# Where two groups of loads stand in SyncE's transfer queue: a fused attention and mixture-of-experts kernel

## The chip, the core and the metric

The kernel runs on one core of a Trainium2 chip. A core has five engines, each of which works through its own list of instructions in order: TensorE (PE) multiplies matrices, VectorE (DVE), ScalarE (ACT) and GpSimd (POOL) do the elementwise work, and SyncE (SP) here does nothing but wait for semaphores and issue DMA transfers. The metric is the device time of one execution in microseconds, lower is better. Times are given as the median of several runs; the profile is one execution.

## What is computed

The reference is one transformer layer over 32 batches of 256 tokens with 128 features: a modulated layer norm, attention with 16 heads of 8 dimensions, a residual, a second layer norm, and a mixture of 8 experts of which each token takes its top two. The attention logits have two parts. One is the usual product of queries and keys. The other is an incidence of "lines": each token yields two lines of six numbers per head, and their product, decayed with the distance of the tokens, is added.

```python
std_logits = jnp.einsum('bhqd,bhkd->bhqk', q, k) * scale
...
write_lines = exterior(w1, w2)
read_lines = exterior(r1, r2)
J_write = jnp.einsum('bthi,ij->bthj', write_lines, _J6)
incidence = jnp.einsum('bqhp,bkhp->bhqk', read_lines, J_write)
weights = decays[:, None, None] ** diffs_pos[None] * past[None].astype(x.dtype)
bias = incidence * weights[None] * bias_scale[None, :, None, None]
logits = std_logits + bias
attn = jax.nn.softmax(logits, axis=-1)
```

## The kernel before

The program has three stages: a setup, the attention (one iteration per batch, software-pipelined over several batches), and the experts. The change is in the attention, on SyncE alone.

**Slots.** The loop variable of the attention is `b`. Each iteration has eight slots, `p` = 0 to 7, one for each pair of heads. In a slot TensorE does, in this order, `scores(b, p)`, `incidences(b, p + 1)` (in slot 7 that is `incidences(b + 1, 0)`), a small job, `prescores` (the row maxima of batch b + 1 are worked out ahead; slot 0 still does pair 7 of b, slot p does pair p - 1 of b + 1), and further small jobs from the table `JOBS`. All of it is in one fixed order, so a wait in front of one of them holds up everything behind it.

**What goes through memory.** The products need keys and queries with heads side by side, in another layout than the one in which they are made. So they are split into bf16 parts, stored to a buffer in device memory (`kq_rows`, three of them in rotation, one per batch), and loaded back:
- `store_dims(jb)` stores the query and key parts of batch jb in six transfers. It waits for `dim_low`, which GpSimd gives at line 1298, in slot 7.
- `store_lines(jb)` stores the line parts in twelve transfers. It waits for `line_low`, which GpSimd gives at line 1269, in slot 3.
- `load_rows(jb, par, half)` loads the rows for half of the heads into `KT` and `QF` (shown as `queries`) in four transfers. `prescores` waits for them.
- `load_lines(jb, half)` loads the raw lines for half of the heads into `KI` and `QI` in four transfers of 72 KB each, two for each quarter of the heads. It waits until the lines of jb are stored and until `incidences` has read the half before. There is one `KI` and one `QI`. `incidences(jb, 0)` waits for the first two transfers of half 0, and `incidences(jb, 4)`, in slot 3, for the first two of half 1.
- `load_peaks(jb, par, half)` loads the negated row maxima, one transfer. It waits for `peakT`, which ScalarE makes at line 1128 (slot 2 for half 1, slot 6 for half 0). `scores(jb, 0)` and `scores(jb, 4)` wait for it.

All of these are issued from SyncE's queue, in the order of `body`. SyncE stands at a wait until it is met, and everything behind it waits too. The issuing of one transfer itself takes SyncE 0.3 to 0.7 us.

Of the kernel before, what the change touches and what calls it, by code (L numbers as in the profile page):

```python
# [87 lines left out]
def live(batch):  # L88
    return not isinstance(batch, int) or 0 <= batch < NB
# [356 lines left out]
def attend(nc, whole, stack, sb, sem, signal, v):  # L446
# [6 lines left out]
    with stack.enter_context(ExitStack()):  # L453
# [177 lines left out]
        with nc.Block() as block:  # L631
            @block.sync
            def _(sp):
                def hold(signal, batch, k=None):

                    wait(sp, signal, batch, k)
                    settle(sp, sp_settled)
# [12 lines left out]
                def store_dims(jb):  # L650

                    for quarter in range(4):
                        hold(rows_loaded[quarter], jb - 3)
                    hold(dim_low, jb)
                    for kq in range(2):
                        spread(slots(jb, kq, "dims"), dim_part[:, :, kq], kq, dims_stored.sem)

                def store_lines(jb):

                    for quarter in range(4):  # L660
                        hold(rows_loaded[quarter], jb - 3)
                        hold(lines_loaded[quarter], jb - 3)
                    hold(line_low, jb)
                    for kq in range(2):
                        half = slice(kq * P, kq * P + P)
                        spread(slots(jb, kq, "raw"), line_part[:, :, kq * T:(kq + 1) * T], kq, lines_stored.sem)
                        spread(slots(jb, kq, "decayed")[:, :, half], line_part[:, :, 2 * T + kq * P:2 * T + (kq + 1) * P], kq, lines_stored.sem)

                def load_rows(jb, par, half):

                    hold(dims_stored, jb)
                    hold(lines_stored, jb)
                    hold(sc_ready, jb - 2, 4 * half + 4)
                    hold(pre_ready, jb - 1, 4 * half + 1)
                    for quarter in (2 * half, 2 * half + 1):
                        heads = slice(4 * quarter, 4 * quarter + 4)
                        done = rows_loaded[quarter].sem
                        sp.dma_start(KT[par][0:RAW0, heads, :], kq_rows[jb % 3][0, 0:RAW0, heads, :]).then_inc(done, 16)
                        sp.dma_start(QF[par][0:RAW0, heads, :], kq_rows[jb % 3][1, 0:RAW0, heads, :]).then_inc(done, 16)

                def load_lines(jb, half):

                    hold(lines_stored, jb)
                    hold(inc_ready, jb - 1, 4 * half + 4)
                    for quarter in (2 * half, 2 * half + 1):
                        heads = slice(4 * quarter, 4 * quarter + 4)
                        done = lines_loaded[quarter].sem
                        sp.dma_start(KI[MR:INC, heads, :], kq_rows[jb % 3][0, RAW0:TOP, heads, :]).then_inc(done, 16)
                        sp.dma_start(QI[MR:INC, heads, :], kq_rows[jb % 3][1, RAW0:TOP, heads, :]).then_inc(done, 16)

                def load_peaks(jb, par, half):

                    hold(used[f"max{half}"], jb)
                    sp.dma_start(QF[par][RAW0:RAW0 + 3, 8 * half:8 * half + 8, :], peakT[half][:]).then_inc(peak_loaded[half].sem, 16)

                def body(b, par):
                    if live(b):
                        load_peaks(b, par, 1)
                    if live(b + 1):
                        load_rows(b + 1, 1 - par, 1)  # L700
                        load_lines(b + 1, 0)
                    if live(b + 2):
                        store_lines(b + 2)
                    if live(b + 1):
                        load_peaks(b + 1, 1 - par, 0)
                        load_lines(b + 1, 1)
                    if live(b + 2):
                        load_rows(b + 2, par, 0)
                    if live(b + 3):
                        store_dims(b + 3)  # L710
# [6 lines left out]
                sp.wait_ge(v["zeros_stored"], 16 * 6)  # L717
                sp.wait_ge(init, 1)
                iterations(sp, body)
                sp.dma_start(xg[E * CAP:XROWS, :].rearrange("(n p) d -> p n d", p=P), pads[:, 8:16, :]).then_inc(padded, 16)  # L720
                sp.wait_ge(pads_known, 1)
# [951 lines left out]
```

## Time and profile before

| | us |
|---|---|
| median of 3 runs (lowest, highest) | 1117.04 (1114.69, 1119.19) |
| the profiled execution | 1114.69 |
| its span, first to last instruction | 1113.0 |
| TensorE busy | 939.3 (84%) |
| GpSimd busy | 809.5 (73%) |
| VectorE busy | 769.6 (69%) |
| ScalarE busy | 723.4 (65%) |
| mean granted clock of TensorE | 0.961 of full speed |

The attention's loop runs from about 90 to 830 us of the span; in front of it is the setup, behind it the experts. In the table "busy" leaves out SyncE, whose issuing is not counted. In the timelines `SPq` is SyncE's queue; a row gives the start of an instruction in us from the span's start, how long it took, its line, and what it writes and reads; `x12` means that twelve in a row are merged. Buffer numbers are left out of names, and the queries buffer `QF` is called `queries`. The TensorE clock has two levels, 2.4 GHz (1.00 in the rows) and 1.2 GHz (0.50).

### The profile page before, as it was taken

The numbers are of one execution on the slowest core, as the hardware profiler recorded it, in microseconds if no ns is written. First come the engines' busy times: TensorE is split into PE (matmuls) and PEld (weight loads), VectorE is DVE, ScalarE is ACT, GpSimd is POOL, SyncE is SP. The second block draws the span as 40 slices with busy tenths as digits, with TensorE's granted clock in tenths as the row PEclk, the third lists the DMA queues.
The fourth block names the chain that finished last, engine by engine and source line by source line (L and its number), as shares of the span: only waits on it lengthen the run. The fifth ranks groups of instructions, "written<-read, shape, count | busy, mean of one in ns | idle before, by whom it ended". The sixth has DMA issues, their size and how long they took to land. (4 is left out here: it accounts for less than half of the span.)

```text
span 1113.0 us, 31465 instructions
## 1 busy us (share of the span) xinstructions
PE 939.3 (84%) x9473; PEld 743.2 (67%) x9473; DVE 769.6 (69%) x2061; ACT 723.4 (65%) x1612; POOL 809.5 (73%) x1351
## 2 busy tenths in 40 slices
PE   2447899898998998998999989888972899999966
PEld 2325677776776777776777777676652688888852
DVE  6566678787787777788687777767756466655536
ACT  3345778877788778788787887877562455555520
POOL 6365678888888888888888888887345366666644
PEclk9999999999999999999899999999995899999989
DMA  8345565655666556565556565665511353333339
GB/s 220 114 138 165 156 187 160 183 159 163 182 170 182 162 156 178 164 184 170 162 163 179 161 180 165 173 176 148 152 49 48 80 168 90 92 92 92 87 140 347
DMA packets 229731, 170.78 MB, mean 153 GB/s; under 512 B 65536, under 2 KB 191808, under 8 KB 229440
## 3 DMA queue, kind: packets, MB, share of 16 engines
q1 hardware_dynamic: 214736, 143.23, 45.5%
q0 software_dynamic: 8448, 17.45, 4.9%
q10 hardware_dynamic: 6384, 8.09, 2.1%
q8 instruction: 83, 1.36, 0.5%
q14 instruction: 80, 0.66, 0.2%
HBM read 90.81 MB, written 77.07 MB: 151 GB/s over the span
## 5 line engine op out<-in xcount | busy, mean ns | idle before, releaser
L926 DVE TENSOR_REDUCE peak<-pre 128x6 f32<-128x768 f32 x256 | 244.5, 955 | 118.2 <-PE pre L766 114.6
L1157 ACT ACTIVATE PT<-sc 128x768 f32<-128x768 f32 x256 | 205.0, 801 | 42.0 <-PE sc L753 39.6
L957 DVE TENSOR_TENSOR sc<-sc,decay 128x512 f32<-128x512 f32 x256 | 177.7, 694 | 37.0 <-PE sc L736 33.6
L1643 POOL DMA_INDIRECT yab<-y_out,xt x136 | 131.5, 967 | 82.8 <-issue 63.3
L1365 POOL DMA_INDIRECT xg<-stage,slot_i x128 | 131.0, 1024 | 60.7 <-issue 27.1
L766 PE MATMUL pre<-causal,identb 128*128 128x256 bf16 x512 | 144.8, 283 | 0.0
L765 PE MATMUL pre<-KT,queries 84*128 84x256 bf16 x512 | 143.7, 281 | 0.0
L764 PE MATMUL pre<-KT,queries 84*128 84x128 bf16 x512 | 116.3, 227 | 18.4 <-DMA queries<-kq_rows 8.6
L750 PE MATMUL sc<-queries,KT 87*128 87x128 bf16 x512 | 101.3, 223 | 20.5 <-DMA queries<-peakT 10.1
L1597 DVE TENSOR_TENSOR hid<-silu,up 128x256 f32<-128x256 f32 x136 | 57.3, 421 | 82.3 <-ACT silu L1551 82.3
L1551 ACT ACTIVATE silu<-up 128x256 f32<-128x256 f32 x136 | 52.4, 385 | 88.6 <-PE up L1487 87.3
L736 PE MATMUL sc<-QI,KI 100*128 100x128 bf16 x1024 | 102.7, 224 | 0.0
L753 PE MATMUL sc<-queries,KT 87*128 87x128 bf16 x512 | 101.0, 222 | 0.0
L752 PE MATMUL sc<-queries,KT 87*128 87x128 bf16 x512 | 100.8, 222 | 0.0
L764 PEld LDWEIGHTS pre<-KT,queries 84*128 84x128 bf16 x512 | 52.5, 103 | 49.9 <-issue 17.1
L1503 PE MATMUL y<-w,hidT 128*128 x544 | 83.1, 275 | 0.1
L780 PE MATMUL pv<-PT,VP 128*32 128x256 f32 x1024 | 82.6, 394 | 0.0
L587 POOL TENSOR_TENSOR outer<-lines 128x256 f32<-128x256 f32 x116 | 80.7, 726 | 0.0
L750 PEld LDWEIGHTS sc<-queries,KT 87*128 87x128 bf16 x512 | 52.2, 102 | 40.9 <-issue 31.6
L1503 PEld LDWEIGHTS y<-w,hidT 128*128 128x128 f32 x544 | 71.4, 191 | 0.3 <-issue 0.3
L736 PEld LDWEIGHTS sc<-QI,KI 100*128 100x128 bf16 x1024 | 71.1, 100 | 0.1
L1485 PE MATMUL up<-queries,x_hi 128*128 x136 | 66.0, 485 | 0.0
(276 smaller groups left out, 2725.8 us busy)
## 6 DMA issues: line engine op xcount, KB each, us to landing
KT<-kq_rows SPq DMA_DIRECT2D x128, 168.0 KB
queries<-kq_rows SPq DMA_DIRECT2D x128, 168.0 KB
kq_rows<-dim_part SPq DMA_DIRECT2D x64, 192.0 KB, 2.4
kq_rows<-line_part SPq DMA_DIRECT2D x64, 144.0 KB
KI<-kq_rows SPq DMA_DIRECT2D x128, 72.0 KB
QI<-kq_rows SPq DMA_DIRECT2D x128, 72.0 KB
xt<-xg SPq DMA_DIRECT2D x136, 65.0 KB, 1.9
kq_rows<-dim_part SPq DMA_DIRECT2D x64, 128.0 KB, 2.3
```

What stands on the lines that cost most here:

```text
L736: last = nc.tensor.matmul(seeded(p)[:, n, t, :], KI[0:INC, h, blk], QI[0:INC, h, blk], start=n == 0 and t == 0, stop=True, skip_group_chec ...
L750: nc.tensor.matmul(seeded(p)[:, n, 0, :], KT[par][0:top, h, first], QF[par][0:top, h, first], start=False, stop=True, skip_group_check=True)
L753: last = nc.tensor.matmul(seeded(p)[:, n, 1, :], KT[par][0:top, h, second], QF[par][0:top, h, second], start=False, stop=True, skip_group_ ...
L764: nc.tensor.matmul(pre[:, n, 0:P], QF[par][0:RAW0, h, 0:P], KT[par][0:RAW0, h, 0:P], start=True, stop=False)
L765: nc.tensor.matmul(pre[:, n, P:3 * P], QF[par][0:RAW0, h, P:T], KT[par][0:RAW0, h, :], start=False, stop=False)
L766: last = nc.tensor.matmul(diagonal(pre, n), identb[:], causal[:].unsqueeze(1).broadcast_to([P, 2, P]), start=False, stop=True)
L926: nc.vector.reduce_max(peak[half][:, i:i + 2, 0:3], pre[:, :, 0:3 * P].rearrange("p n (g k) -> p n g k", g=3), AX.X)\
L957: nc.vector.tensor_tensor(seeded(p), seeded(p), decay[:, 2 * p:2 * p + 2, :].unsqueeze(2).broadcast_to([P, 2, NT, P]), ALU.mult).then_inc( ...
L1157: nc.scalar.activation(PT[p % 4][:], sc[:, window], ACT.Exp).then_inc(exped.sem, 1)
L1365: nc.gpsimd.indirect_dma_start(xg[0:E * CAP, :], bass.IndirectOffsetOnAxis(slot_i[:, t, k:k + 1], 0), stage[par][:, t, k, :], None).then_i ...
L1503: last = nc.tensor.matmul(y[r % 2][:, 0:D], hidT[r % 2][:, m * P:(m + 1) * P], w3[:, span(e, 1), m, :].rearrange("p e d -> p (e d)"), star ...
L1643: nc.gpsimd.indirect_dma_start(yab, bass.IndirectOffsetOnAxis(xt[r][:, D:D + 1].bitcast(i32), 0), y_out[r % 8][:], None).then_inc(y_sent[r ...
```

## The change

In `body` of SyncE's program `load_lines(b + 1, 0)` moves from before `store_lines(b + 2)` to behind it. `load_lines(b + 1, 1)`, which stood behind `load_peaks(b + 1, 1 - par, 0)`, moves to the start of the next iteration, where it is `load_lines(b, 1)`: it comes behind `load_rows(b + 2, par, 0)` and `store_dims(b + 3)` of its old iteration, and in front of `load_peaks(b, par, 1)`. The transfers, their sizes and their waits stay the same, and the other four engines' instructions are the same in the same order.

```diff
 def body(b, par):
     if live(b):
+        load_lines(b, 1)
         load_peaks(b, par, 1)
     if live(b + 1):
         load_rows(b + 1, 1 - par, 1)
-        load_lines(b + 1, 0)
     if live(b + 2):
         store_lines(b + 2)
     if live(b + 1):
+        load_lines(b + 1, 0)
         load_peaks(b + 1, 1 - par, 0)
-        load_lines(b + 1, 1)
     if live(b + 2):
         load_rows(b + 2, par, 0)
     if live(b + 3):
         store_dims(b + 3)
```

SyncE's queue at the place where the first half of the lines is loaded, in an early batch. `KT` and `queries` are targets of `load_rows`, `KI` and `QI` of `load_lines`, `kq_rows0<-line_part` is the first of the twelve transfers of `store_lines`. Before:

```order
L679 DMA queries<-kq_rows2 84x1024
L688 DMA KI<-kq_rows2 36x1024 [waits lines_stored,inc_ready]
L689 DMA QI<-kq_rows2 36x1024
L688 DMA KI<-kq_rows2 36x1024
L689 DMA QI<-kq_rows2 36x1024
L648 DMA kq_rows0<-line_part 96x3x256 [waits rows_loaded0,lines_loaded0,rows_loaded1,lines_loaded1,rows_loaded2,lines_loaded2,rows_loaded3,lines_loaded3,line_low]
```

And now, at the end of the same twelve stores (the first row is their last transfer):

```order
L648 DMA kq_rows0<-line_part 96x128
L688 DMA KI<-kq_rows2 36x1024 [waits lines_stored,inc_ready]
L689 DMA QI<-kq_rows2 36x1024
L688 DMA KI<-kq_rows2 36x1024
L689 DMA QI<-kq_rows2 36x1024
L694 DMA queries<-peakT0 3x8x256 [waits used_max0]
L678 DMA KT1<-kq_rows0 84x1024 [waits dims_stored,lines_stored,sc_ready,pre_ready]
```

The four loads stood in front of the stores and of the stores' wait for `line_low`; they now stand behind all twelve stores and in front of the peaks of half 0.

The second half of the lines, on the same queue. Before, it followed the peaks of half 0:

```order
L694 DMA queries<-peakT0 3x8x256 [waits used_max0]
L688 DMA KI<-kq_rows2 36x1024 [waits lines_stored,inc_ready]
L689 DMA QI<-kq_rows2 36x1024
L688 DMA KI<-kq_rows2 36x1024
L689 DMA QI<-kq_rows2 36x1024
L678 DMA KT1<-kq_rows0 84x1024 [waits dims_stored,lines_stored,sc_ready,pre_ready]
```

Now it follows the last of the six transfers of `store_dims`. (The wait that the row of `peakT1` names is the semaphore of the peaks of half 1; it has the number of one of the setup, `gates_ok`.)

```order
L648 DMA kq_rows1<-dim_part 128x256
L688 DMA KI<-kq_rows2 36x1024 [waits lines_stored,inc_ready]
L689 DMA QI<-kq_rows2 36x1024
L688 DMA KI<-kq_rows2 36x1024
L689 DMA QI<-kq_rows2 36x1024
L694 DMA queries<-peakT1 3x8x256 [waits gates_ok]
L678 DMA KT1<-kq_rows0 84x1024 [waits dims_stored,lines_stored,sc_ready,pre_ready]
```

The rows of half 0 (`KT1<-kq_rows0`, four transfers) and the six stores of the dims no longer have these four loads in front of them; the peaks and the rows of half 1 now have.

## Rows read from the trace of the kernel before

**Rows 1.** Part 1 of the page: busy us (share of the span), instructions.
```profile
PE 939.3 (84%) x9473; PEld 743.2 (67%) x9473; DVE 769.6 (69%) x2061; ACT 723.4 (65%) x1612; POOL 809.5 (73%) x1351
```

**Rows 2.** Waits of TensorE: line <- releaser: us in total, times, longest.
```profile
PE sc L750 <- DMA queries<-peakT: 10.1, 11, 1.7
...
PE pre L764 <- DMA queries<-kq_rows: 8.6, 9, 2.1
```

**Rows 3.** Waits of SyncE's own queue, 100 to 800 us, same columns.
```profile
SPq L57 <- ACT peakT L1128: 63.7, 35, 5.0
SPq L57 <- POOL dim_part L1298: 21.0, 21, 2.6
```

**Rows 4.** Timeline of SyncE, 499 to 530 us: start, duration, line, names, count.
```profile
499.16 5.81 SPq L648 DMA_DIRECT2D kq_rows<-line_part  x12
...
506.42 0.31 SPq L688 DMA_DIRECT2D KI<-kq_rows  x1
...
507.73 0.37 SPq L689 DMA_DIRECT2D QI<-kq_rows  x1
508.43 0.31 SPq L678 DMA_DIRECT2D KT<-kq_rows  x1
...
512.23 3.03 SPq L648 DMA_DIRECT2D kq_rows<-dim_part  x6
516.80 0.72 SPq L694 DMA_DIRECT2D queries<-peakT  x1
...
519.11 0.39 SPq L679 DMA_DIRECT2D queries<-kq_rows  x1
...
521.05 0.37 SPq L689 DMA_DIRECT2D QI<-kq_rows  x1
522.08 7.03 SPq L648 DMA_DIRECT2D kq_rows<-line_part  x12
529.23 0.73 SPq L694 DMA_DIRECT2D queries<-peakT  x1
```

**Rows 5.** Timeline of TensorE, one batch and the last: first matmuls of incidences.
```profile
505.26 0.39 PE L736 MATMUL sc<-QI,KI 100*128 100x128 bf16 x4
...
516.87 0.39 PE L736 MATMUL sc<-QI,KI 100*128 100x128 bf16 x4
...
528.20 0.39 PE L736 MATMUL sc<-QI,KI 100*128 100x128 bf16 x4
...
808.34 0.39 PE L736 MATMUL sc<-QI,KI 100*128 100x128 bf16 x4
```

**Rows 6.** Line L736: duration ns min/median/max, first and last start.
```profile
L736 PE MATMUL sc<-QI,KI x1024: 217/218/314, 92.0 to 824.2; 100*128 100x128 bf16 x171
```

**Rows 7.** Timelines of GpSimd and ScalarE: what SyncE waits for.
```profile
510.97 1.16 POOL L1298 TENSOR_TENSOR dim_part<-dim_rest,dim_part 128x512 bf16<-128x512 f32 x1
...
519.93 1.66 POOL L1269 TENSOR_TENSOR line_part<-line_rest,line_part 96x768 bf16<-96x768 f32 x1
...
516.33 0.37 ACT L1128 ACTIVATE peakT<-bank 24x256 bf16<-24x256 f32 x1 [0.41 <-PE bank L823]
```

**Rows 8.** Store line L648, and all transfers of kq_rows: issue to landing.
```profile
L648 SPq DMA_DIRECT2D kq_rows<-line_part x384: 326/457/1920, 60.7 to 788.9; - x192
...
DMA to landing us min/median/max: 1.7/2.5/8.5
```

**Rows 9.** Stretches: busy us per engine, TensorE clock, DMA share, GB/s.
```profile
374.97:381.80 6.83, 6.57 (x89) 5.00 (x87) 5.56 (x12) 5.54 (x13) 6.75 (x12) 1.00 0.43 131
385.30:392.10 6.80, 6.80 (x45) 5.07 (x46) 3.43 (x11) 2.90 (x5) 6.00 (x9) 0.50 0.44 121
453.55:456.96 3.41, 2.23 (x28) 1.85 (x26) 2.82 (x8) 3.33 (x8) 2.29 (x7) 1.00 0.78 203
457.00:460.40 3.40, 3.40 (x28) 2.59 (x26) 2.10 (x6) 2.08 (x5) 2.88 (x6) 0.50 0.50 126
91.80:808.30 716.50, 649.86 (x7648) 508.67 (x7647) 542.49 (x1275) 553.09 (x1097) 588.06 (x1085) 0.98 0.59 168
```

## The prediction, made before the changed kernel was run

> **What bounds the kernel now.** I read the busy shares first. TensorE leads with 84% of the span [rows 1], and over the attention it is busy 649.9 of 716.5 us, with GpSimd at 588.1 [rows 9]. So TensorE sets the pace there and GpSimd is the nearest other engine. The 31 steps from the first incidences of batch 0 (92.0 us [rows 6]) to those of batch 31 (808.34 [rows 5]) take 716.3 us, 23.1 us a batch. Next I read what TensorE waits for: of transfers only the peaks (10.1 us in 11 waits) and the rows (8.6 us in 9) [rows 2]. The lines, which this change moves, are in no wait: they land in time now.
>
> Then SyncE's own queue. It is not busy in the profile's sense, but it has little room. It waits only for peakT (63.7 us in 35 waits) and for dim_low (21.0 us in 21) [rows 3], together about 85 us of the 700 that the view covers, 2.8 us a batch. Nearly all of the other 20 us of a batch go into issuing. So the order of this queue is a schedule, and I follow one batch, 18, whose rows are undisturbed: TensorE comes to its incidences at 505.26, to its slot 3 at 516.87, and to the first incidences of batch 19, the next of the chain, at 528.20 [rows 5], a step of 22.94 us.
>
> **The change part by part.** Nothing is added or removed, so there is no direct cost. What counts is which wait or issue each load now stands behind.
>
> Lines, half 0. They were issued before the stores and now come behind all twelve. In batch 18's iteration the stores run from 522.08 to 529.11 [rows 4], and TensorE wants these lines at 528.20. So even with the old times they would be issued after they are wanted. The stores do start earlier, as four loads no longer stand in front. How much earlier has two bounds. The queue gives one: the rows of half 1 end at 519.50, the waits in front of the stores took 0.66 us (521.42 to 522.08), so 520.2 at the earliest before what comes next. The other is line_low, ready at 519.93 + 1.66 = 521.59 [rows 4, 7].
>
> Lines, half 1. They now follow the stores of the dims. Those wait for dim_low, ready at 510.97 + 1.16 = 512.13 [rows 7], and run from 512.23 to 515.26. That row hangs on GpSimd's slot 7, behind work that TensorE's slot 7 feeds, so I keep its distance of 6.9 us from the incidences. Four line loads took 506.42 to 508.10, 1.7 us, and 0.33 us passed between groups of loads [rows 4]. So they would be issued from 515.6 to 517.3. TensorE wants the first two in slot 3, at 516.87 [rows 5], and they land at about 518.6 (landing: below). That is a new wait of 1.7 us. The peaks of half 1 come after them at 517.5, 0.7 us later than the 516.80 of before.
>
> Now the chain from there, on SyncE alone. Peaks and rows of half 1 took 516.80 to 519.50, 2.7 us, so they end at 520.2. With 0.66 us of waits the stores could start at 520.9; by line_low of before at 521.7. I take 521.3, as GpSimd gets more room when TensorE is slower. The stores took 5.81 us in one iteration and 7.03 in the next [rows 4]; I take 6.4, and they end at 527.7. (Twelve at the median of 0.457 us would be 5.5 us without the gaps between them [rows 8].) The first two line loads need 0.5 us until the second is issued and 2.5 us, the median from issue to landing of this buffer's transfers [rows 8], until it has landed: 530.7. TensorE stands at 528.2, so it waits 2.5 us there. The wait of slot 3 is not added to this. It falls between the peaks and slot 7, a stretch in which SyncE is the longer way, so it only takes from the 2.5.
>
> The step becomes 530.7 - 505.26 = 25.4 us against 23.1 in the mean, 2.3 us more, over 31 steps 71 us. The low end of this term: stores from 520.9, 5.81 us long, landing at the shortest 1.7 us; the lines are there at 520.9 + 5.8 + 0.5 + 1.7 = 528.9, a step of 23.6, 16 us in all. The high end: 521.7 + 7.0 + 0.5 + 4.0 = 533.2, a step of 27.9, 150 us; the 4.0 is my choice between the median and the longest 8.5 us [rows 8], which cannot be the rule.
>
> What gets better is inside this sum. The rows of half 0 and the peaks of half 0 had waits of 8.6 and 10.1 us in all [rows 2]. The rows follow the end of the stores by some 3 us as they do now, and TensorE comes later, so both waits should go, but a step set by SyncE gives no time back for them.
>
> The clock. TensorE's granted clock is 0.98 in the attention, with short stretches at 0.50, such as 385.30 to 392.10 and 457.00 to 460.40 [rows 9]. Just before the second, from 453.55 to 456.96, TensorE was busy 2.23 of 3.41 us with 28 matmuls, while elsewhere it runs at about 90%. This light stretch lies in slots 5 to 7, in front of the place where I expect the new wait. So with 2.5 us of idling put directly behind the light work I expect the clock to fall in nearly every batch, not in six of them. Price: 45 matmuls ran in 6.80 us at 0.50, 89 in 6.83 at 1.00 [rows 9], so a low stretch costs about half its length, 1.7 or 3.4 us. I take 2.5 us for one, and 2.0 us as the mean over batches, as part of it falls where TensorE waits for SyncE anyway. Six falls are in the step of before already, 6 x 2.5 / 31 = 0.5. That leaves 1.5 us a batch, 47 us. Ends: 0 (no more falls than now) and 3.4 - 0.5 = 2.9 us a batch, 90 us.
>
> The Trainium skill ("TensorE: Matmul & The Clock Gate", section "Why this matters for your kernels") warns of throughput drops for idle gaps longer than the one that I expect here. By that rule taken alone the clock would stay up and the time would be that of the first rival below. The trace speaks against it: in the stretch before the fall no such gap exists, only thin work.
>
> Sum: 71 + 47 = 118 us on the profiled execution's own 1114.7 gives 1233. That execution is the fastest of the three, 2.3 us under the median, so a median would be 1233 to 1235, and I say 1234.
>
> **Rivals.**
> 1. The wait comes but the clock does not fall more often than now. For it: the wait is split in two, 1.7 us in slot 3 and the rest in slot 7, and dense work is between them. Against it: the falls of now come after a stretch with far less idling. Time: 1114.7 + 71 = 1186.
> 2. Both are dearer. The loads now stand right behind twelve and six stores and share the transfer engines with them, so landing takes 4 us, and low stretches are long. Time: (27.9 - 23.1) x 31 = 149 for the step and some 20 for the clock, since most of it then falls into the wait: 1284.
> 3. Not slower. The queue freed in front of the stores lets them start early enough, and the lines still land in time; then the waits for rows and peaks are gained, 8.6 + 10.1 = 18.7 us, and the time is 1096. It decides at one point: the stores of batch 18 must end by 528.2 - 3.0 = 525.2. Their earliest start of 520.9 and their shorter length of 5.81 give 526.7, so this needs 1.5 us from somewhere in each batch, and the half 1 lines must be in time as well.
> 4. The move has no effect, as something else holds the loads: they also wait for inc_ready. For half 0 that is incidences of slot 2, met long before. The time would be 1117. Nothing in the rows supports it.
>
> **How the numbers follow.** The forecast (a wait for lines in nearly every batch and more clock falls, 1205 to 1260) has a chance of 0.60, rival 1 0.22, rival 2 0.13, rival 3 0.03, rival 4 0.02. The range of 8 in 10 is 1174 to 1268: it takes in most of rival 1 (a step term a little under 71) and stops below rival 2. A difference under 0.5% is what a measurement of this kernel can just not tell from none. Faster by more than that: 0.03; within: 0.02; slower: 0.95.
>
> **What would show it.** In the changed profile TensorE must have a wait ended by the DMA of QI or KI at L736, about once a batch, of 1 to 3 us, in slot 7, and perhaps a second in slot 3. The waits for queries<-kq_rows and queries<-peakT must be near zero. SyncE's queue must wait for peakT less than the 63.7 us of now, and the lines of half 0 must be issued within 0.2 us of the last store. The step must be 25 to 28 us. The granted clock over the attention must be clearly below 0.98; if it is not, rival 1 holds. If no wait at L736 appears, the chain is wrong as a whole. The stores of the lines should start 15.6 to 16.4 us after the step's first incidences; if they start more than 1 us outside of that, line_low or the peaks move differently than I took them.

## The result, and the profile after

The changed kernel takes 1223.9 us (median of 4 runs, 1220.9 to 1229.6) against 1118.1 before (4 runs). The ratio is 1.0945 with a 95% interval of 1.088 to 1.101. The forecast was 1234 with a range of 1174 to 1268. The profiled execution of the changed kernel took 1230.0 us, 6 us more than the median, so what is read from it stands a little high.

The time is lost in the attention alone. Below are stretches of the changed kernel: busy us of PE, PEld, DVE, ACT and POOL, then TensorE's clock, the DMA share and GB/s. The first is the attention's 31 steps (it answers the last row of [rows 9]), the second the rest of the program; then one step at full clock, the end of another step, and the low stretch behind it.

```profile
91.39:922.07 830.68, 696.88 (x7648) 532.27 (x7646) 546.33 (x1275) 551.96 (x1097) 588.91 (x1085) 0.92 0.50 145
922.07:1228.30 306.23, 256.13 (x1690) 209.18 (x1687) 169.25 (x553) 138.20 (x458) 170.93 (x190) 0.90 0.39 117
...
769.20:794.50 25.30, 21.14 (x251) 16.39 (x251) 18.29 (x43) 18.40 (x37) 20.22 (x37) 1.00 0.55 157
...
518.20:521.70 3.50, 1.91 (x24) 1.34 (x20) 2.46 (x10) 2.67 (x5) 3.02 (x6) 1.00 0.61 152
521.70:528.50 6.80, 5.58 (x38) 4.11 (x39) 2.30 (x6) 0.38 (x1) 3.51 (x5) 0.50 0.45 140
```

The 31 steps take 830.7 us, not 716.4: 26.8 us each, not 23.1. DVE, ACT and POOL did the same number of instructions in nearly the same busy time (they differ by 1 to 4 us). PE's busy time rose by 47 us at the same number of matmuls, which is the clock: 0.92 in place of 0.98.

The waits of TensorE over the whole program (total us, times, longest) show where the rest went. They answer [rows 2].

```profile
PE sc L736 <- DMA QI<-kq_rows: 95.6, 49, 3.9
...
PE bank L830 <- ACT h2T L1139: 10.2, 21, 0.7
...
PE pre L764 <- DMA queries<-kq_rows: 2.2, 3, 1.6
...
PE sc L750 <- DMA queries<-peakT: 0.2, 1, 0.2
```

The lines, which were in no wait before, now hold TensorE for 95.6 us. The waits for rows and peaks have gone (8.6 to 2.2 us, 10.1 to 0.2), and the wait for h2T, of which the prediction said nothing, shrank from 26.7 us to 10.2. None of this was gained: these waits lie inside a step that the wait for the lines now ends.

SyncE's queue in that step at full clock, as a timeline. The rows answer [rows 4].

```profile
774.88 3.04 SPq L648 DMA_DIRECT2D kq_rows<-dim_part  x6
778.12 0.32 SPq L688 DMA_DIRECT2D KI<-kq_rows  x1
...
780.69 0.76 SPq L694 DMA_DIRECT2D queries<-peakT  x1
...
784.01 0.39 SPq L679 DMA_DIRECT2D queries<-kq_rows  x1
785.06 5.83 SPq L648 DMA_DIRECT2D kq_rows<-line_part  x12
791.07 0.31 SPq L688 DMA_DIRECT2D KI<-kq_rows  x1
791.41 0.38 SPq L689 DMA_DIRECT2D QI<-kq_rows  x1
```

And TensorE's incidences in the same step, with the idle time ahead of them in brackets (answering [rows 5]):

```profile
769.14 0.40 PE L736 MATMUL sc<-QI,KI 100*128 100x128 bf16 x4 [2.48 <-DMA QI<-kq_rows]
...
781.12 0.40 PE L736 MATMUL sc<-QI,KI 100*128 100x128 bf16 x4 [0.19 <-DMA QI<-kq_rows]
...
794.53 0.41 PE L736 MATMUL sc<-QI,KI 100*128 100x128 bf16 x4 [2.69 <-DMA QI<-kq_rows]
```

The step from 769.14 to 794.53 is 25.39 us. TensorE was ready for the next batch's incidences at 794.53 - 2.69 = 791.84, and at that moment SyncE had only just begun to issue the lines (791.07 and 791.41). They landed 3.1 us after the second issue began. The small wait of 0.19 us is the one in slot 3.

Apart from the last, shorter step it is the only one of the 31 at full clock throughout. The usual step has a fall of the clock near its start. An example is the step from 496.27 to 522.92, with a low clock from 497.8 to 501.2, just behind its first incidences. SyncE's queue in it, and TensorE's next incidences:

```profile
503.32 3.03 SPq L648 DMA_DIRECT2D kq_rows<-dim_part  x6
...
509.13 0.76 SPq L694 DMA_DIRECT2D queries<-peakT  x1
...
513.42 5.85 SPq L648 DMA_DIRECT2D kq_rows<-line_part  x12
...
522.92 0.61 PE L736 MATMUL sc<-QI,KI 100*128 100x128 bf16 x4 [2.81 <-DMA QI<-kq_rows]
```

The dims start 7.1 us into this step, the peaks of half 1 at 12.9 and the stores of the lines at 17.2, against 5.7, 11.6 and 15.9 in the step at full clock. So a low stretch makes TensorE's part of the loop longer, SyncE starts its own part later, and the next lines come later in turn: the step takes 26.65 us. Over the steps of batches 1 to 29 the stores start 17.2 us into the step in the median.

SyncE's own waits, 100 to 900 us (answering [rows 3], whose view ends at 800):

```profile
SPq L57 <- POOL dim_part L1298: 169.1, 29, 7.0
SPq L57 <- ACT peakT L1128: 18.0, 23, 2.6
SPq L57 <- POOL line_part L1269: 12.9, 19, 1.0
```

SyncE waits little for the peaks of half 1 now (18.0 us, 63.7 before), as the line loads in front of them use up that room. Its idle time sits in front of the dims: 169 us, 21 before. What holds dim_low back is TensorE's wait in slot 7: the chain over ScalarE (lines 1130, 1117, 1213) to GpSimd's line 1298 begins with a small job of TensorE behind it (ScalarE's line 1130 waits 113.8 us for that job, 15.4 before). So SyncE's queue is both idle, from the rows to the dims, and full, from the dims to the lines. That alone does not say that the dims set the step: in the step at full clock peakT was ready at 780.60 and the peaks were issued at 780.69, so the way over TensorE's slot 2 and ScalarE's peakT is just as long. The first experiment separates the two.

### The profile page after: what moved, and what is told of

It is laid out like the page before. It is cut to its first block and busy times, and to the rows that moved or that the text cites. A ratio compares the mean times of both kernels' runs of the same rounds, so it can differ in the third digit from the quotient of the medians.

```text
span 1228.3 us, 31465 instructions
## 1 busy us (share of the span) xinstructions
PE 989.3 (81%) x9473; PEld 768.3 (63%) x9473; DVE 773.1 (63%) x2061; ACT 722.4 (59%) x1612; POOL 810.2 (66%) x1351
## 5 line engine op out<-in xcount | busy, mean ns | idle before, releaser
L736 PE MATMUL sc<-QI,KI 100*128 100x128 bf16 x1024 | 103.7, 225 | 96.0 <-DMA QI<-kq_rows 95.6
L766 PE MATMUL pre<-causal,identb 128*128 128x256 bf16 x512 | 150.0, 293 | 0.0
L765 PE MATMUL pre<-KT,queries 84*128 84x256 bf16 x512 | 148.8, 291 | 0.0
L736 PEld LDWEIGHTS sc<-QI,KI 100*128 100x128 bf16 x1024 | 68.6, 100 | 105.8 <-DMA QI<-kq_rows 105.4
L764 PE MATMUL pre<-KT,queries 84*128 84x128 bf16 x512 | 119.3, 233 | 11.6 <-DVE peak L926 7.3
L1298 POOL TENSOR_TENSOR dim_part<-dim_rest,dim_part 128x512 bf16<-128x512 f32 x32 | 37.0, 1158 | 122.4 <-ACT dim_part L1213 122.4
L780 PE MATMUL pv<-PT,VP 128*32 128x256 f32 x1024 | 94.6, 446 | 0.0
L764 PEld LDWEIGHTS pre<-KT,queries 84*128 84x128 bf16 x512 | 54.6, 107 | 39.6 <-issue 16.7
L1130 ACT ACTIVATE x_all<-bank 128x256 f32<-128x256 f32 x32 | 12.3, 383 | 113.8 <-PE bank L845 113.8
L1117 ACT ACTIVATE line_val<-bank 96x512 f32<-96x512 f32 x32 | 19.0, 592 | 90.3 <-PE bank L812 90.3
```

Of the source, the lines that this page charges most:

```text
L736: last = nc.tensor.matmul(seeded(p)[:, n, t, :], KI[0:INC, h, blk], QI[0:INC, h, blk], start=n == 0 and t == 0, stop=True, skip_group_chec ...
L764: nc.tensor.matmul(pre[:, n, 0:P], QF[par][0:RAW0, h, 0:P], KT[par][0:RAW0, h, 0:P], start=True, stop=False)
L765: nc.tensor.matmul(pre[:, n, P:3 * P], QF[par][0:RAW0, h, P:T], KT[par][0:RAW0, h, :], start=False, stop=False)
L766: last = nc.tensor.matmul(diagonal(pre, n), identb[:], causal[:].unsqueeze(1).broadcast_to([P, 2, P]), start=False, stop=True)
```

## Experiments

Line numbers differ by a few between these kernels. "Falls" are low stretches of the TensorE clock in the 31 steps, counted in each trace: 6 before, 28 in the changed kernel. "Wait in slot 7" is the sum of TensorE's idle time in front of the first incidences over 30 batches: 0 before, 83.5 us in the changed kernel, 2.8 us each.

**The first half alone.**

```diff
-                        load_lines(b + 1, 0)
                     if live(b + 2):
                         store_lines(b + 2)
                     if live(b + 1):
+                        load_lines(b + 1, 0)
                         load_peaks(b + 1, 1 - par, 0)
                         load_lines(b + 1, 1)
```

> Only the first half of the lines moves behind the twelve stores; the second half stays where it was, between the peaks of half 0 and the rows. Theory A (the loss is SyncE's chain from the peaks of half 1 over the stores to the first lines, which the move of half 0 alone makes): the wait of TensorE at L736 in slot 7 stays at 2.8 us a batch (about 84 us in all), the clock falls about 28 times as in the changed kernel, the slot 3 wait of 0.4 us vanishes but gives nothing back, and the time is 1215 to 1230. Theory B (the second half's move makes a good part of the loss, by holding up the peaks of half 1 and by the wait in slot 3): 1120 to 1170.

1221.7 us (1220.0 to 1223.4), ratio 1.0958 (1.0901 to 1.1015): all of the loss. Falls 26, wait in slot 7 92.3 us, none in slot 3. The waits of TensorE, 85 to 930 us:

```profile
PE sc L738 <- DMA QI<-kq_rows: 92.3, 30, 3.6
PE bank L832 <- ACT h2T L1141: 20.2, 28, 1.0
```

Here each of the 30 waits is in front of slot 7's incidences. Theory A holds, theory B falls. In this kernel no line loads stand between the dims and the peaks of half 1, and SyncE's own waits, 85 to 930 us, are split:

```profile
SPq L57 <- POOL dim_part L1300: 100.0, 29, 5.2
SPq L57 <- ACT peakT L1130: 90.8, 33, 8.5
```

The peaks of half 1 are issued 13.1 us into the step in the median, as in the changed kernel, and now after a wait for peakT in nearly every step. So the loop that sets the step needs neither the dims nor the second half of the lines. It runs from TensorE's incidences to slot 2, to peakT, to SyncE's peaks and rows of half 1, the twelve stores and the first loads, and back to TensorE. In the changed kernel the way over the dims and the line loads takes the same time beside it.

**The second half alone.**

```diff
                     if live(b):
+                        load_lines(b, 1)
                         load_peaks(b, par, 1)
...
                         load_peaks(b + 1, 1 - par, 0)
-                        load_lines(b + 1, 1)
```

> Only the second half of the lines moves behind the stores of the dims. Theory A: no wait in slot 7; a wait of 1.3 to 1.9 us in slot 3 of each batch, as dim_low comes 6.9 us after the step's first incidences, the stores take 3.2, and the loads 3.1 until they have landed (13.3 against 11.6 us). It lies between dense work, so the clock falls no more often than before (6 times, at most 10). Step 24.0 to 24.8 us, time 1145 to 1165. Theory B: the loss is as large as that of both moves together, over 1190. A third view, that the slot 3 wait is hidden behind others as in the changed kernel: 1112 to 1125.

1121.0 us, ratio 1.0065 (1.0032 to 1.0098). Slower by 0.65%, not by 3 to 5%: theory A's size missed by far and the third view was right. The waits of TensorE in this kernel:

```profile
PE sc L738 <- DMA QI<-kq_rows: 27.6, 27, 3.0
PE sc L752 <- DMA queries<-peakT: 5.3, 8, 1.6
PE bank L832 <- ACT h2T L1141: 4.2, 9, 1.1
...
PE pre L766 <- DMA queries<-kq_rows: 2.4, 3, 2.0
```

Two things went otherwise. The wait in slot 3 is 1.0 us a batch, not 1.7, as dim_low came 6.3 us into the step in the median, not 6.9: GpSimd, it seems, had caught up a little. And the new 27.6 us took the place of others: h2T fell from 26.7 to 4.2, peaks from 10.1 to 5.3, rows from 8.6 to 2.4, together 33.5 us less. My reading is that a short wait in slot 3 lets the engines behind the other waits catch up; no run shows it by itself.

**The wait filled with work.** In the changed kernel, ahead of `incidences(b + 1, 0)` in slot 7:

```diff
+                def filler(b):
+                    if not live(b - 1):
+                        return
+                    was = before("res", b - 1)
+                    wait(pe, used[was[0]], was[1])
+                    B = bank[BANK["res"]]
+                    for _ in range(20):
+                        nc.tensor.matmul(B[:, 0:T], identb[:], causal[:].unsqueeze(1).broadcast_to([P, 2, P]), start=True, stop=True)
...
                        if p == 7 and live(b) and live(b + 1):
+                            filler(b)
                             incidences(b + 1, 0)
```

> The changed kernel, with 20 additional matmuls of 256 columns into the bank of the next small job, in front of the incidences of slot 7; their results are overwritten. They take some 2.2 us at full clock, in which TensorE waited. It shows what the clock costs by itself. Theory A (the falls come from the idle wait behind the light slots, and cost 1.9 us a batch): fewer than 10 falls in the attention, step 25.3 to 25.8 us, time 1175 to 1195. Rival (the falls come from something else, such as the wait of slot 3 or the thin work of slots 5 and 6): 25 falls or more, time 1220 to 1235. If TensorE's own work set the step, the fill would add its 2.2 us: over 1260.

1188.0 us (1181.6 to 1189.9), ratio 1.0639 (1.0574 to 1.0705). Falls 5, step 25.5 us. The stretch of its 31 steps, same columns as above:

```profile
91.38:882.42 791.04, 717.74 (x8247) 562.84 (x8246) 544.64 (x1281) 553.02 (x1098) 590.38 (x1087) 0.98 0.51 153
```

Six hundred matmuls more than the changed kernel, the same order in SyncE's queue, and 36 us less. The clock is back at 0.98, and the wait in slot 7 at 22.8 us. So this run splits the loss. By its ratio, about 71 us (64 to 79 by the interval, of some 1117) belong to the chain, and about 36 us (1223.9 less 1188.0; 34 by the two ratios) to the clock. With 23 falls fewer, that is 1.6 us a fall.

**Ten in place of twenty.** The same with half of the matmuls:

```diff
-                    for _ in range(20):
+                    for _ in range(10):
```

> The changed kernel with ten additional matmuls of 256 columns in front of the incidences of slot 7, where twenty left 5 falls of the clock and none left 28. They fill about 1.1 of the 2.8 us. Theory A (the falls follow the idle time of slot 7, with little effect under some 1.3 us, as the run with nine stores in front showed 9 falls at 1.25 us of wait): the remaining wait is 1.5 to 1.9 us, falls 6 to 20, time 1185 to 1208. Rival (only the length of the step and its order count, and the work in slot 7 does not matter): 28 falls and 1220 to 1228.

1191.4 us (1188.6 to 1205.5), ratio 1.0678 (1.0634 to 1.0721). The profiled execution was the slowest, 1205.5; it had 15 falls and 55.8 us of waiting in slot 7, 1.9 us a batch. The other four runs, at 1189 to 1198, had a higher mean clock than it (0.950 to 0.960 against 0.943). So the median runs may well have had fewer falls than 15. Within theory A's range, and half of the fill brings nearly all of the gain.

**Work added in slot 5 of the changed kernel**, six such matmuls in front of the jobs that follow `prescores`, none in slot 7:

```diff
                             prescores(pb, par if p < 1 else 1 - par, pp)
+                        if p == 5 and live(b) and live(b - 1):
+                            filler(b)
                         jobs(b, par, p, 1)
```

Here `filler` waits for `used["out"]` of b - 1 and writes that job's bank.

> The changed kernel with six additional matmuls of 256 columns in slot 5, none in slot 7. In the order of the kernel before these took the falls from 6 or 8 to 2. Theory A (the wait of 2.8 us in slot 7 is enough by itself): 18 to 28 falls, wait at L736 in slot 7 of 80 us or more, 1205 to 1228. Rival (the thin work of slots 5 and 6 starts the falls and the wait only adds to it): under 10 falls, 1180 to 1200.

1222.5 us (1216.1 to 1228.6), ratio 1.0968 (1.0902 to 1.1034), falls 28, wait in slot 7 84.7 us. In the 4 us ahead of the waits in slot 7 TensorE is now busy 97% of the time in the median, against 86% in the changed kernel. So the wait alone is enough for the falls; the thin work ahead of it is not needed.

**The first half between the stores.** The kernel before, with `store_lines` split so that six transfers stand ahead of `load_lines(b + 1, 0)` and six behind it:

```diff
-                        load_lines(b + 1, 0)
                     if live(b + 2):
-                        store_lines(b + 2)
+                        store_lines(b + 2, 0, 6)
+                    if live(b + 1):
+                        load_lines(b + 1, 0)
+                    if live(b + 2):
+                        store_lines(b + 2, 6, 12)
```

> As the kernel before, but the first half of the lines is issued after six of the twelve stores, not ahead of them and not behind them. Theory A (only the time until these loads land counts, 2.8 us too late behind twelve stores): six stores are 3.1 us, so the wait in slot 7 is 0 to 0.4 us, the clock falls 4 to 10 times and the time is 1112 to 1130, the same as before. Rival (any store in front of the loads makes them slow, for the traffic that they share): a wait of over 1 us a batch and over 1150.

1114.5 us, ratio 1.0019 (0.9979 to 1.0058), falls 3. The wait for the lines is 3.5 us in 8 times:

```profile
PE sc L759 <- DMA queries<-peakT: 15.8, 26, 1.7
...
PE sc L745 <- DMA QI<-kq_rows: 3.5, 8, 0.7
```

Stores in front of the loads cost nothing that the runs resolve as long as the loads land about in time. The waits for peaks and rows rose (10.1 to 15.8 us, 8.6 to 14.2), and that is not seen in the time either.

**Nine stores in front**, the same with 9 for 6:

```diff
-                        store_lines(b + 2, 0, 6)
+                        store_lines(b + 2, 0, 9)
                     if live(b + 1):
                         load_lines(b + 1, 0)
                     if live(b + 2):
-                        store_lines(b + 2, 6, 12)
+                        store_lines(b + 2, 9, 12)
```

> The first half of the lines is issued after nine of the twelve stores (after six it cost nothing, after twelve 2.8 us of wait in slot 7). Theory A (the wait grows by the time of the stores in front once the slack is used up, and the clock's falls come with the wait): three stores are 1.5 us, so the wait is 1.2 to 1.6 us a batch; the clock falls 10 to 25 times; step 24.5 to 25.7 us, time 1150 to 1190. Rival (the falls need the full wait of 2.8 us): at most 8 falls and 1145 to 1155.

1135.1 us (1130.9 to 1142.4), ratio 1.0190 (1.0139 to 1.0241). The wait in slot 7 is 37.5 us, 1.25 us a batch, within theory A's range, but there are only 9 falls and the time is under both ranges. The expectation added the new wait to the old step. The step of the profiled execution (1142.4 us, the slowest of the six) is 24.0 us, 0.9 more than before, as the waits for peaks and part of those for h2T went (18.3 us left of 26.7, and 1.7 of 10.1):

```profile
PE sc L745 <- DMA QI<-kq_rows: 37.4, 28, 2.5
PE bank L839 <- ACT h2T L1148: 18.3, 24, 1.2
...
PE sc L759 <- DMA queries<-peakT: 1.7, 2, 1.5
```

With six, nine and twelve stores in front the ratio is 1.002, 1.019 and 1.096. The last three stores cost far more than the three before them; between those two kernels the falls went from 9 to 26, and the step from 24.0 to 26.5 us.

**Three attempts at a faster order.** First, rows of half 0 ahead of the second half of the lines:

```diff
                         load_peaks(b + 1, 1 - par, 0)
-                        load_lines(b + 1, 1)
                     if live(b + 2):
                         load_rows(b + 2, par, 0)
+                    if live(b + 1):
+                        load_lines(b + 1, 1)
```

> An order that the readings suggest: as the kernel before, but the rows of half 0 are issued ahead of the second half of the lines, directly behind the peaks of half 0. The lines of half 1 have some 7 us of slack there. The wait for queries<-kq_rows (8.6 us, 9 times before) goes; the lines bring no wait. If time saved on TensorE stays saved: 1104 to 1111. If other waits take it up (peaks, h2T), as half 1's move alone showed in the other direction: 1111 to 1116.

1111.7 us (12 runs), ratio 0.9988 (0.9960 to 1.0017): no difference. In the attention (85 to 830 us) the rows' wait went from 6.5 to 0.2 us, as expected, but the wait for h2T rose from 26.7:

```profile
PE bank L832 <- ACT h2T L1141: 30.4, 28, 1.2
...
PE pre L766 <- DMA queries<-kq_rows: 0.2, 1, 0.2
```

Next, the peaks of half 0 after nine of the twelve stores as well:

```diff
-                        store_lines(b + 2)
+                        store_lines(b + 2, 0, 9)
                     if live(b + 1):
                         load_peaks(b + 1, 1 - par, 0)
                     if live(b + 2):
+                        store_lines(b + 2, 9, 12)
                         load_rows(b + 2, par, 0)
```

> As the run before, and the peaks of half 0 are issued after nine of the twelve line stores, not after all, so that they land 1.5 us earlier. Both waits (10.1 and 8.6 us before) go. Saved time stays saved: 1097 to 1105. Taken up by other waits, since GpSimd is near its limit: 1106 to 1114.

1113.4 us (12 runs), ratio 0.9977 (0.9942 to 1.0012): no difference either. Over the same stretch the peaks' wait fell to 3.2 us, but the rows', meant to stay at nothing, was 13.3, as three stores now stand between the peaks and the rows. The wait for h2T fell to 19.1.

Last, on top of both, the six matmuls in slot 5, where TensorE waits for h2T, with the same edit as in the run with slot 5 above.

> As the run before, and TensorE does six additional matmuls of 256 columns in slot 5, into a free bank, where it otherwise waits for h2T (1.2 us in many batches); the results are overwritten. Theory A on the clock (the falls start from the thin work and the wait of slots 5 to 7): the 6 falls of the attention become 0 or 1 and save 1.5 to 3 us each, 10 to 15 us: 1088 to 1100. If the falls of the kernel before have another cause: their number stays, and the time is that of the run before or up to 10 us more.

1108.7 us (1103.7 to 1113.1, 12 runs), ratio 0.9963 (0.9933 to 0.9993). It is the fastest kernel here, by 0.4%, too little for the expected 1088 to 1100. The falls went to 2, from 7 in the run before it, but removing them brought little: 23 of its 31 steps are 22.9 to 23.2 us long. In the kernel before, the steps with a fall were 24.1 to 24.9 us, and in two of six cases the next one was only 22.3, so part of it was caught up. What holds these steps at 22.9 us was not settled. GpSimd, busy 587 of 707 us and with the most work after TensorE, is a candidate, no more.

## Why the prediction was right, and where it was not

**Lines, half 0, behind twelve stores: right, with its size.** The clean step is 25.39 us against 25.4 worked out. The prediction had the stores begin at 15.6 to 16.4 us into the step and TensorE wait 2.5 us; they began at 785.06 - 769.14 = 15.9, and it waited 2.69. The chain's term was 71 us. The run with the filled wait, which takes most of the falls away and leaves the chain, is about 71 us slower than the kernel before. The first half alone makes the whole loss.

That the step agrees to a hundredth is luck, as its parts do not. In this step the peaks of half 1 came 0.7 us earlier than worked out (11.55 us in, not 12.2), peaks and rows took 3.7 us and not 2.7, the stores 5.83 and not 6.4, and the landing 3.1 and not 2.5. Over the steps of the filled kernel the medians are nearer: stores from 15.6 us in, 6.6 us long, landing 2.7 us after the second issue, step 25.6. So the mechanism and the size hold to some 0.3 us a step, not better. One reading of the prediction was too strong as well: "nearly all of the other 20 us" of SyncE went into issuing. Over the stretch of [rows 3] the issues add up to 16.7 us a batch; the rest are small gaps between them.

**Lines, half 1: mis-sized.** The step with "a new wait of 1.7 us" in slot 3 failed in size: it is 12.5 us in all, 0.4 a batch, and 1.0 a batch where this half is moved alone. It kept the distance of dim_low at 6.9 us, while GpSimd, given any slack, catches up (6.3 in that experiment; in the clean step the dims begin 774.88 - 769.14 = 5.7 us in). In the other steps the dims come late (7.3 us in, in the median), but the low clock behind slot 7 makes TensorE late for slot 3 as well (13.8 us in, with the wait, against 11.8 before), so that the lines are nearly there. That this wait would not add to the sum was right. The peaks of half 1 were put 0.7 us late. They were not: in the clean step they were issued 11.55 us in, at once when peakT was ready, and before the change 11.54.

**The clock: right in kind, price too high.** Twenty-eight falls in 31 steps; the prediction had nearly every batch. A fall was put at 2.5 us, of which 2.0 would count, and 1.5 us a batch net, 47 us. The filled wait gives 36 us, 1.2 a batch, 1.6 us for each fall that it took away. TensorE's busy time did rise by 47 us, so part of it must lie where TensorE waits anyway: from 521.70 to 528.50 TensorE was busy 5.58 of 6.80 us. The prediction added the clock to a step whose start of the stores stayed at 15.6 to 16.4 us. They start at 17.2 us in the median and at 18.9 at the latest, in some steps more than the 1 us outside that the prediction allowed, because the fall delays peakT and with it SyncE. The clock's cost comes through the chain and not beside it. That the clock falls was argued from a stretch of thin work before [rows 9]. The filled wait shows that the idle time is the cause, and the fill in slot 5 that the thin work is not needed. The Trainium skill ("TensorE: Matmul & The Clock Gate", section "Why this matters for your kernels") warns of idle gaps that are longer than most of these. Here the shorter ones were enough: of the 30 waits in slot 7, 19 were 1.7 to 3.0 us long, and a fall began within 4.5 us of the start of 17 of them. (The longest wait in front of L736 is 3.9 us, the mean 2.8.)

**Sum.** 118 us forecast, 1223.9 - 1118.1 = 105.8 measured. Of the 12 us too much 11 are the clock's term; the interval of the filled run alone is 15 us wide, so the split is no finer than that.

**Other waits: right for rows and peaks.** They went, and gave nothing back. The prediction did not name the wait for h2T, the largest of all, which also gives way: it is smaller in each kernel with a new wait for lines (4.2, 10.2, 18.3, 20.2 us) and larger (30.4) where the rows' wait alone was removed, though not where peaks and rows together kept their 16.5 us (19.1). Small moves of this queue changed the time less than the waits they made or removed, and three of the expectations behind the prediction (second half alone, nine stores, work in slot 5 on the new order) were off for it. My reading, which no run tests by itself: a chain that is 2.5 us longer than the step leaves no room for such give and take, one of 1 us does.

**Rivals.** Rival 1 (no more falls than now, 1186) describes the kernel with the filled wait, 1188.0, and not the changed one. Rival 2 (landing of 4 us) is out: TensorE went on 3.1 us after the second issue began in the clean step, 2.8 us in the median and 3.6 at most over the steps of batches 1 to 29. Rivals 3 and 4 are out by the result.

## What to carry to other kernels

A queue that issues transfers is a schedule even where the profile counts it as idle: add up its issue times, and for each transfer compare the moment of its landing with the moment it is wanted. Moving a load costs nothing until its slack is used up (here behind six of twelve stores). Then the first transfers too many are in part taken up by other waits (0.9 us a step for three stores), the next ones are not, and the clock can add half as much again. A slower clock costs most where the late engine feeds the very queue that it waits for. Where the step is held by several engines in turn, a wait taken away comes back as another, so look for the longest chain rather than add up waits.

## What the runs showed of the hardware

- Idle waits of TensorE of 2.8 us in the mean, once in 27 us of otherwise dense work, were followed by the lower clock 27 times in 30 (28 falls in all in the 31 steps). With 1.25 us of waiting in slot 7 a batch there were 9 falls, with 1.9 us 15 (both counted in the slowest execution of their kernel), with 0.8 us (the filled wait) 5. Matmuls whose results nobody uses, run while TensorE waited for a transfer, made the kernel 36 us faster.
- The changed kernel had 102 us more of low clock than the one before, and TensorE was busy 47 us longer. The filled wait took 109 us of low clock away, and the program became 36 us shorter.
- SyncE took 0.3 to 0.8 us to issue most of the transfers (single ones up to 2.4): in the clean step 5.83 us for the twelve stores of 24 to 144 KB and 3.04 us for the six of 64 to 192 KB. The time does not follow the size: a transfer of 12 KB (the peaks) held the queue 0.74 us in the median, one of 168 KB (the rows) 0.4 us.
